# Splitting, choosing and turning moved to other places and engines in a graph-attention and expert kernel

**Profiler page.** The page is one execution under the profiler, slowest core; times in us unless marked ns, Lnnn a source line. Parts: engine busy times, 40 slices in busy tenths (PEclk is TensorE's granted clock), DMA queues, the critical chain, the costliest instruction groups (busy, mean ns, idle before and its releaser), DMA issues. The chain is left out here.

```text
span 794.4 us, 14881 instructions
## 1 busy us (share of the span) xinstructions
PE 679.0 (85%) x5665; PEld 593.7 (75%) x5666; DVE 597.5 (75%) x941; ACT 462.1 (58%) x758; POOL 204.8 (26%) x187
## 2 busy tenths in 40 slices
PE   3999949999999999999999997889734899999500
PEld 3777709999999999999999995667422688888400
DVE  6577987888899999999999997877679633344354
ACT  4654779988888888888898853555531111111000
POOL 1700001211223222322223310011232322232474
PEclk9799968999999999999999998999975899999855
DMA  9111014111101110110100049501123455555587
GB/s 319 66 54 53 1 46 141 56 54 54 54 29 54 54 54 28 54 55 28 64 2 2 2 159 338 198 9 45 54 81 107 123 162 163 170 166 158 172 285 243
DMA packets 37962, 78.57 MB, mean 99 GB/s; under 512 B 4592, under 2 KB 5872, under 8 KB 37872
## 3 DMA queue, kind: packets, MB, share of 16 engines
q1 hardware_dynamic: 32224, 59.15, 21.1%
q0 software_dynamic: 5680, 18.62, 9.1%
HBM read 59.14 MB, written 20.45 MB: 100 GB/s over the span
## 5 line engine op out<-in xcount | busy, mean ns | idle before, releaser
L819 ACT ACTIVATE sg<-p_s,d_bias 128x512 fp8e4<-128x512 f32 x512 | 298.9, 759 | 42.7 <-PE p_s L1080 42.7
L1189 PE MATMUL p_acc<-uv,sg 128*128 128x195 bf16 x2048 | 257.4, 248 | 2.8 <-DVE sg L878 2.8
L1195 PE MATMUL p_acc<-uv,m 128*128 128x195 bf16 x2048 | 257.3, 248 | 0.0
L1189 PEld LDWEIGHTS p_acc<-uv,sg 128*128 128x128 fp8e4 x2048 | 180.6, 98 | 7.6 <-DVE sg L878 3.7
L1195 PEld LDWEIGHTS p_acc<-uv,m 128*128 128x128 fp8e4 x2048 | 180.0, 97 | 0.4 <-DVE m L883 0.3
L741 POOL TENSOR_TENSOR sums<-sums,scale 128x520 f32<-128x520 f32 x32 | 45.0, 1407 | 337.8 <-DVE sums L894 337.8
L878 DVE SCALAR_TENSOR_TENSOR sg<-sg,adj 128x512 uint32<-128x512 uint32 x128 | 113.7, 888 | 7.1 <-ACT sg L819 6.9
L883 DVE TENSOR_TENSOR m<-sg,adj 128x512 uint32<-128x512 uint32 x128 | 103.2, 807 | 4.4
L1351 ACT ACTIVATE xt_hi<-p_t 128x512 fp32r<-128x512 f32 x39 | 23.3, 598 | 119.0 <-PE p_t L1493 119.0
L894 DVE TENSOR_REDUCE sums<-p_acc 128x130 f32<-128x390 f32 x128 | 69.5, 561 | 24.3 <-PE p_acc L1195 18.2
L1436 DVE TENSOR_TENSOR ring<-p_y,eb_bc 128x512 f32<-128x512 f32 x39 | 27.0, 692 | 73.6 <-PE p_y L1507 72.9
(11 more groups left out here) (244 smaller groups left out, 958.9 us busy)
## 6 DMA issues: line engine op xcount, KB each, us to landing
adj_in<-in_adj_t SPq DMA_DIRECT2D x32, 512.0 KB, 3.6
y_d<-ring SPq DMA_DIRECT2D x39, 256.0 KB, 3.3
ew_raw<-in_expert_w SPq DMA_DIRECT2D x8, 1024.0 KB, 12.8
x<-in_x SPq DMA_DIRECT2D x4, 1024.0 KB, 8.1
xn_d<-num SPq DMA_DIRECT2D x4, 1024.0 KB, 5.3
out_x<-x SPq DMA_DIRECT2D x16, 256.0 KB, 4.0
xs<-in_x SPq DMA_DIRECT2D x3, 1024.0 KB, 10.3
eb_bc<-in_expert_b SPq DMA_DIRECT2D x8, 256.0 KB, 4.8
```

The costliest lines, as they stand in the source:

```text
L819: act.activation(sg[:, half % RH, g % GH, j, :], p_s[:, n % 2, :], ACT.Sign, bias=d_bias[:, t, h:h + 1], saturate=False).then_inc(sign_don ...
L1189: pe.matmul(p_acc[:, i, DXX // 2:DXX], sg[:, ring, g, j, here], uv[:, first + j, h, 1].rearrange("p k d -> p (k d)"), start=(first + j == ...
L1195: mm = pe.matmul(p_acc[:, i, 0:DXX // 2], m1[:, ring, g, j, here], uv[:, first + j, h, 0].rearrange("p k d -> p (k d)"), start=False, stop ...
```

**Timings so far.**

| what | value |
|---|---|
| time, median of 3 | 797.49 us (796.22 to 797.88) |
| the profiled execution's own time | 796.25 us |
| its span | 794.4 us |
| PE busy | 679.0 us (85%) |
| DVE busy | 597.5 us (75%) |
| ACT busy | 462.1 us (58%) |
| POOL busy | 204.8 us (26%) |
| PE busy, 560 to 580 us of the span | 13.71 of 20 us, granted clock 0.93 |
| PE busy, 580 to 600 us | 7.92 of 20 us, granted clock 0.67 |
| PE busy, 600 to 620 us | 9.72 of 20 us, granted clock 0.50 |

**Task.**

```python
# x (2048, 512), adj (2048, 2048), 8 heads of 64, 8 experts of 512x512, float32
def _L0_gnn_ref(x, adj, W, a1, a2, W1, b1, W2, b2, W3, b3, W4, b4):
    Wh = jnp.einsum('nf,hfd->hnd', x, W)
    e = jax.nn.leaky_relu(e_src[:, :, None] + e_dst[:, None, :], ALPHA)
    e = jnp.where(adj[None] > 0, e, NEG)
    att = jax.nn.softmax(e, axis=-1)
    h = jax.nn.elu(jnp.einsum('hnm,hmd->hnd', att, Wh))
    enc = jnp.transpose(h, (1, 0, 2)).reshape(x.shape[0], -1)
    out = jax.nn.relu(enc @ W1.T + b1)      # 512 -> 256
    out = jax.nn.relu(out @ W2.T + b2)      # 256 -> 128
    out = jax.nn.relu(out @ W3.T + b3)      # 128 -> 256
    return out @ W4.T + b4                  # 256 -> 512

def _L0_ffn_ref(x, gate_W, gate_b, expert_W, expert_b):
    scores = jnp.maximum(x @ gate_W + gate_b, EPS)
    p = jax.nn.softmax(scores, axis=-1)
    _, topk_idx = jax.lax.top_k(p, 2)
    ...
    return jnp.einsum('bsef,bse->bsf', y, comb) / K   # y: the experts' outputs

x = x + _L0_gnn_ref(_layernorm(x), adj, ...)
x = x + _L0_ffn_ref(_layernorm(x)[None], ...)[0]
```

**Patch.** The layers' weights are split on ScalarE and VectorE behind heads 27, 28 and 29 in place of the last one, and the parts of the bias b4 are made two heads after each other from head 24 on. The first turn of chunk 0 comes one half head earlier, and layer 1 waits for each of the attention's sums by itself. The lower parts of all five early experts are made on GpSimd, one in each chunk; their upper parts on ScalarE come in the middle of the chunk. The gate's bias is added by ScalarE as it copies the gate's rows out. The choices are made chunk by chunk, those of chunks 0 and 1 in the middle of chunks 2 and 3, the two others behind the last chunk, none in the next block. The normalised tiles are turned tile by tile, each when it is ready.

```diff
-            gb_sb = sb(lay, "gb_sb", [P, E])
+            gb_col = sb(lay, "gb_col", [P, E])[0:E, 0:1]
...
+            CHOICE = 7
+            choice_room = colsum[:].rearrange("p h d -> p (h d)")
+            choice_gt, choice_eq = choice_room[:, 0:TC * E * E], choice_room[:, TC * E * E:2 * TC * E * E]
+            cut_at = (("w2", "w3", "gate"), ("w4",), ("w1",))
...
-                yield dve.tensor_tensor(mine, mine, gb_sb[:].unsqueeze(1).broadcast_to([P, count, E]), ALU.add)
                 yield dve.tensor_scalar(mine, mine, GATE_EPS, None, ALU.max)
...
                     for c in range(NC):
-                        if c == NC - 1:
-                            pool.wait_ge(y_cut, 5 * NC)
-                            early_lo(3)
+                        pool.wait_ge(y_cut, 5 * (c + 1))
+                        early_lo(c)
                         pool.wait_ge(mean_s, TC * (c + 1))
...
-                        act.activation(g_rows, p_m[0:E, 3, :], ACT.Copy).then_inc(gr_out, 1)
+                        if c == 0:
+                            act.wait_ge(small_in, 48)
+                        act.activation(g_rows, p_m[0:E, 3, :], ACT.Identity, bias=gb_col).then_inc(gr_out, 1)
...
+                    def weight_hi(*names):
+                        for name in names:
+                            act.wait_ge(*raw_in[name])
+                            if name == "w4":
+                                act.wait_ge(b4_s, 5)
+                            act.activation(cut[name][0][:], raw[name][:], ACT.Copy).then_inc(raw_hi, 1)
...
+                        if n >= HEADS - 5 and n < HEADS - 2:
+                            weight_hi(*cut_at[n - HEADS + 5])
                     exp(NT - TC - 1, e_sb[:])
-                    for i, (name, src, k, m_) in enumerate(layers):
...
                         if c == 0:
                             exp_last(2)
+                        if c < NC:
+                            if c == 1:
+                                act.wait_ge(enc_s, NT)
+                            early_hi(c)
                         if c:
                             rows_out(c - 1)
...
                             enc_hi(c + 1)
-                            if c == 1:
-                                act.wait_ge(enc_s, NT)
-                            early_hi(c)
                         if c == NC - 1:
-                            early_hi(3)
                             act.wait_ge(mm_done, LAYERS * NC)
                             early_hi(4)
...
-                    def early_lo(e):
-                        dve.wait_ge(ewhi_a_s, e + 1)
-                        dve.tensor_tensor(ew_lo[:, e], ew_raw[:, e], ew_hi[:, e].bitcast(F32), ALU.subtract).then_inc(ewlo_a_s, 1)
+                    def choice(c):
+                        dve.wait_ge(small_in, 48)
+                        dve.wait_ge(g_out, c + 1)
+                        for n, ins in enumerate(choose(dve, slice(c * TC, (c + 1) * TC), choice_gt, choice_eq)):
+                            ins.then_inc(choice_s, 1)
+                            dve.wait_ge(choice_s, CHOICE * c + n + 1)
...
                             elu(earlier, e_sb[:])
-                            cut_weights()
                             enc_lo(0)
                         collect(n)
...
-                        if n in (HEADS - 5, HEADS - 3):
-                            bias_parts((n - HEADS + 5) // 2)
+                        if n in (HEADS - H, HEADS - H + 1):
+                            bias_parts(n - HEADS + H)
+                        if n >= HEADS - 5 and n < HEADS - 2:
+                            weight_lo(*cut_at[n - HEADS + 5])
...
                             hidden_lo(c, 2, 0)
+                        if 2 <= c < NC:
+                            choice(c - 2)
...
-                        if 1 <= c < NC:
-                            early_lo(c - 1)
-                    tiles = slice(0, NT - TC)
-                    dve.wait_ge(small_in, 48)
-                    dve.wait_ge(g_out, NC - 1)
-                    dve.wait_ge(mm_done, LAYERS * NC)
-                    for n, ins in enumerate(choose(dve, tiles, choice_tmp[:, 0, :], choice_tmp[:, 1, :])):
-                        ins.then_inc(choice_s, 1)
-                        dve.wait_ge(choice_s, n + 1)
+                    choice(NC - 2)
+                    choice(NC - 1)
...
                     def layer1(c):
                         if c == 0:
                             pe.wait_ge(raw_lo, len(layers))
-                            pe.wait_ge(acc_read, TC * HEADS)
...
                         for o in range(F1 // P):
+                            if c == 0:
+                                pe.wait_ge(acc_read, TC * (HEADS - 1) + o + 1)
...
                     def layer2(c):
                         if c:
                             pe.wait_ge(x2_s, c * TC)
+                        else:
+                            pe.wait_ge(acc_read, TC * HEADS)
...
                     def turn_norm(c):
-                        pe.wait_ge(xn2_s, (c + 1) * TC)
                         if c + 1 < NC:
                             pe.wait_ge(e_lo, (c + 2) * KF)
-                        for f in range(KF):
-                            for i in range(TC):
+                        for i in range(TC):
+                            pe.wait_ge(xn2_s, c * TC + i + 1)
+                            for f in range(KF):
                                 mm = pe.transpose(p_t[:, f, i * P:(i + 1) * P], spare(c)[:, i, f * P:(f + 1) * P], id_sb[:])
-                            mm.then_inc(turned2, 1)
+                                if i == TC - 1:
+                                    mm.then_inc(turned2, 1)
...
-                            if n == HEADS - 1 and at == NHALF - 1:
+                            if n == HEADS - 1 and at == NHALF - 2:
                                 turn_enc(0)
...
-                    last = slice(NT - TC, NT)
                     dve.wait_ge(xn2_out, 16 * NC)
-                    for n, ins in enumerate(choose(dve, last, gt, eq)):
-                        step(ins)
```

More of the change, by code:

```diff
@@ L223, in layer_kernel @@
                 et_lo = sb(lent, "et_lo", [P, KF, CH], F32R)
-                with ExitStack() as lent2:
-                    pad(lent2, CH * 4)
-                    choice_tmp = sb(lent2, "choice_tmp", [P, 2, (NC - 1) * TC * E * E])
                 y_f = sb(lent, "y_f", [P, 2, CH])
@@ L723, in _ @@
                     sp.wait_ge(head_done, HEADS)
-                    for dst, src in ((gb_sb[:], gate_b.partition_broadcast(P)), (tri[:], before.partition_broadcast(P)),
+                    for dst, src in ((gb_col, gate_b.rearrange("(e o) -> e o", o=1)), (tri[:], before.partition_broadcast(P)),
                                      (prefix_sb[:].rearrange("p a c -> p (a c)"), prefix)):
@@ L957, in bias_parts, with weight_lo @@
                             dve.tensor_tensor(b4_rows[64:96, :], b4_rest[64:96, :], b4_rows[64:96, :], ALU.subtract).then_inc(b4_s, 1)
-                    def cut_weights():
-                        for i, (name, src, k, m_) in enumerate(layers):
-                            dve.wait_ge(raw_hi, i + 1)
+                    def weight_lo(*names):
+                        for name in names:
+                            dve.wait_ge(raw_hi, [entry[0] for entry in layers].index(name) + 1)
                             dve.tensor_tensor(cut[name][1][:], raw[name][:], cut[name][0][:].bitcast(F32), ALU.subtract).then_inc(raw_lo, 1)
@@ L1257, in layer_kernel @@
             work = ring[:].rearrange("p r f -> p (r f)")
-            gt, eq = work[:, 0:TC * E * E], work[:, TC * E * E:2 * TC * E * E]
             cmp = work[:, XR * F:][:, 0:NS * E]
@@ L1283, in layer_kernel @@
             mixed, out_s = sem("mixed"), sem("out_s")
-            AT_SEL, AT_PR, AT_Q, AT_SLOT, AT_STORES = 9, 11, 28, 31, 48
+            AT_SEL, AT_PR, AT_Q, AT_SLOT, AT_STORES = 1, 3, 20, 23, 40
             def slot_tiles(eng, body):
```

**Predicted.** Between attention's end and the routed experts' first product no engine is full; a chain of short steps across TensorE, ScalarE and VectorE was taken to bound it. Savings of 3 + 4 + 4.5 = 11.5 us give 786 us, range 781.5 to 791.

**Effect.** New time over old: 0.9854, so faster.

The changed kernel takes 786.31 us (median of 4 runs, 784.07 to 787.7); the kernel before takes 797.68 us beside it. The ratio is 0.9854 with a 95% interval of 0.9823 to 0.9884, so 11.4 us are gone (797.68 - 786.31). The profiled execution took 786.38 us, its span is 784.6 us.

A forecast was written before the change was run, and what follows sets the result against it.

The forecast's parts named there:

- 3 us at attention's end: Between the last head and layer 1: cutting weights in earlier heads and waiting per tile removes TensorE's 2.9 us idle; 3 us.
- 4 us in the chunks: TensorE's waits for normalised tiles in the first three chunks, 5.5 us: faster rstd add and single-tile turns save 4 us.
- 4.5 us at the last chunk and the routing: Last chunk's end: choice follows its scores, 3 us; 1 us from rstd and some from single turns; 4.5 us together.
- the slot loop and the gather behind it stay as they are: Behind the routing: the slot loop and the following gather were claimed unchanged, with no gain or loss counted.
- The add for rstd: GpSimd's add in the chunks, 2.15 us while VectorE cuts an expert: estimated 1 us less without that cut.
- The choices, 3 us forecast: Last chunk's choice, 592.61 to 595.58 us behind the block's end, now follows its scores, earlier ones spread; 3 us.
- The way to slower that was named: Heads 27 to 29: added copies hold TensorE up; mid-chunk ScalarE cuts delay every second layer's successor 2 us; about 799.5 us.

**Why the prediction was right.**

The forecast was 786 us, a sum of 3 us at attention's end, 4 us in the chunks and 4.5 us at the last chunk and the routing; 786.31 us were measured, 11.4 us less than before. **The main cause is that TensorE no longer waits for the normalised tiles, and the largest part of that is turning (transposing) each tile as it is ready.** TensorE's waits for these tiles fell from 12.6 us in four to 3.7 us in one. With the turns alone made to wait for four tiles again the kernel took 792.17 us, 5.9 us more, and the waits were 9.0 us.

The total hides two errors that cancel:

- **Won up to the routing: 13.7 us, 11.5 forecast.** From attention's end, chunk 0's statistics come 3.5 us earlier, chunks 0 to 3 take another 4.8 us less, and the last chunk's end with the choices 5.4 us less. The second and the third term were a little low. The first was too high: only 2.0 of the 3.5 us go back to the part that it priced, and 1.5 us came with TensorE's clock, for which it had no term: luck.
- **Given back behind it: over 3 us, none forecast.** The step that failed is the sentence that the slot loop and the gather behind it stay as they are. The routing's table, loaded when the block ends, became a wait of 0.75 us. The slot loop stayed at TensorE's lower clock for 4.9 us of products in place of 2.3, which costs 0.7 us. The gather back to the nodes began 2.5 us after GpSimd's last semaphore step in place of 0.8.

Part by part:

- **Attention's end, 3 us forecast.** The wait was named rightly, and it was worth about 2 us. With the weights' split put back into the last head TensorE stands idle for 2.90 us again, but chunk 0's statistics come 2.0 us later, the routing begins only 1.5 us later, and the kernel takes 788.32 us, 2.0 us more by the medians. VectorE divides the last tiles beside layer 1, and what it hands on moved by 2.0 us; 0.9 us more went in a turn that took 3.41 us in the changed kernel and 2.50 us with the split put back. The other 1.5 us of the trace's 3.5 came with the clock. Layer 1 began at a granted clock of 0.50 before, took 8.6 us, and ScalarE waited 1.30 us for it; it ran at 1.00 and took 5.7 us in the changed kernel, and the same behind the same idle time with the split put back. So the removed idle time did not buy the clock.
- **The add for rstd, the normalising factor, forecast 1 us shorter.** In chunks 1 to 3 it went from 2.15 us to 0.20 us, about 2 us. With the lower parts of experts 0 to 2 put back on VectorE it takes 2.15 us again and the routing begins 4.4 us later. The Trainium skill, on the page "SBUF — State Buffer", section "Who interferes with whom", states that a VectorE instruction with two inputs in SBUF contends with a GpSimd one that reads SBUF, and that the order of issue decides which of the two is blocked. The trace agrees: in that kernel VectorE makes a lower part from 550.49 to 552.75 us, and the add that begins behind it at 550.65 ends at 552.81.
- **What was given back of it.** The kernel with those lower parts on VectorE takes 787.13 us, only 0.8 us more than the changed one. Five more GpSimd instructions moved the first gather back to a place in its instructions where it stands still for 2.5 us. With the lower parts on VectorE and six idle memsets on GpSimd this hole is 2.8 us and the kernel takes 789.58 us; with the lower parts on GpSimd and twelve memsets it is 0.8 us and the kernel takes 784.33 us. So the place makes the hole, and not the work. By time only the first of the two shows it; the second's ratio to the kernel before, 0.9861, is the changed kernel's 0.9854 within its interval.
- **The choices, 3 us forecast.** With them put back the routing begins 2.7 us later, its ids come 2.0 us later, and the kernel takes 787.49 us, 1.2 us more. The wait for the table is gone there and the slot loop leaves the lower clock sooner, which takes the rest.

The way to slower that was named, VectorE and ScalarE too full in the late heads and cuts in mid-chunk, did not come about. Attention ends at 476.88 us in place of 476.28, layer 1 follows the last head with no idle time, and in the chunks the turns follow layer 1 at once, although ScalarE's making of the upper parts stands in mid-chunk; this move and the gate's bias were not tried alone. What makes GpSimd stand still at that place was not shown. The Trainium skill, on the page "Runtime: NRT & Kernel Launch", section "Instruction fetch mechanics", states that an engine's instructions are refilled in blocks of 256 and that the cost is mostly hidden; no run here shows the fetch itself.

The four parts that were put back singly delay the routing by 5.7, 4.4, 2.7 and 1.5 us, 14.3 us together beside the 13.7 us won. The intervals of three of the four overlap the changed kernel's; only the turns stand clear by time. The shares of the others rest on the traces, one each, counted from attention's end.

**What to carry to other kernels.**

Where an engine waits for the last of several tiles, look first at whether it could begin with the first one: here a changed loop order and one wait per tile were worth more (5.9 us) than any of the three other parts that were put back singly (2.0 us at most). Sum what a change wins up to the next stage, and then ask apart what that stage does when it starts earlier: a table that was long there, a clock that was up, an instruction that was at hand may no longer be. A small operation on GpSimd ahead of a wait is worth a look at what VectorE does beside it.

**What was not expected of the hardware.**

- Five instructions more on GpSimd, far ahead and off the path, delayed a gather by 1.7 us (2.5 against 0.8 us from the last semaphore step), and memsets that do nothing move this hole to and fro.
- TensorE's lower clock moved and did not go. By windows of the trace (busy us and instructions by engine, then the granted clock, the DMA share and GB/s), before, changed, and with the weights' split put back:

```profile
480.00:484.00 4.00, 4.00 (x10) 3.04 (x10) 2.86 (x7) 0.37 (x1) 0.93 (x4) 0.50 0.99 350
484.00:488.00 4.00, 3.94 (x15) 2.87 (x13) 2.28 (x5) 2.29 (x5) 0.00 (x0) 0.85 0.86 299
488.00:492.00 4.00, 2.42 (x7) 1.16 (x7) 2.88 (x6) 2.29 (x4) 0.00 (x0) 1.00 1.04 399
```

```profile
484.00:488.00 4.00, 2.47 (x6) 1.49 (x5) 2.75 (x6) 1.84 (x4) 0.00 (x0) 0.69 0.90 328
488.00:492.00 4.00, 2.52 (x6) 1.49 (x6) 3.80 (x8) 3.07 (x4) 0.00 (x0) 0.50 0.99 371
492.00:496.00 4.00, 4.00 (x21) 3.69 (x19) 2.74 (x6) 4.00 (x8) 0.00 (x0) 0.53 1.05 393
```

```profile
480.00:484.00 4.00, 3.77 (x17) 3.16 (x18) 1.96 (x6) 0.00 (x0) 1.79 (x4) 1.00 0.93 352
```

Before, 1.2 GHz (0.50) came behind the idle time of 2.89 us, and the first half of layer 1 ran at it. With the split put back the idle time is 2.90 us, and layer 1 ran at 2.4 GHz (1.00), as in the changed kernel. There 1.2 GHz came in layers 2 and 3, where TensorE was busy for 2.5 of 4 us; the turn of chunk 1 behind them took 3.41 us in place of 1.91. Before, TensorE was busy for 2.4 of 4 us in these layers and kept 2.4 GHz. So neither tells the clock by itself, and what set it stays open.
